# The run-out of the retention chain: other banks for the turned heads, and the older tile's scaling ahead of the newer tile's sums

## The chip, the cores and the metric

The kernel runs on one core of a Trainium2 chip. The metric is the device time of one execution in microseconds; the profile adds the span from the first to the last instruction and the clock that TensorE was granted (full is 2.4 GHz, half is 1.2 GHz). Engines: PE is TensorE, DVE is VectorE, ACT is ScalarE, POOL is GpSimd, SP issues the DMAs.

## The reference

One Perceiver block over x (16 x 64 x 256), in float32, in three residual stages:

```
x = x + cross_attention(layernorm(x), ctx_2048, mask)       # 16 heads, 1601 context rows, int8-like linears
x = x + retention(layernorm(x))
x = x + experts(layernorm(x))                               # 16 experts, top 4, and a shared one
```

The change lies in the second stage:

```
Q, K = xpos(X @ W_Q), xpos(X @ W_K);  V = X @ W_V            # 16 heads of 16
Y  = ((Q @ K^T) * D) @ V                                     # D: causal decay for each head
Yn = (Y - mean_head(Y)) / sqrt(var_head(Y) + eps) * gn_weight + gn_bias
out = (silu(X @ W_G) * Yn) @ W_O
```

and its neighbour is the third: routing logits from the layer-normed result, and the shared expert's gate, up and down products, then a loop over the experts' hidden tiles.

## The kernel before

The 1024 tokens are 8 tiles of 128 (`TILES`), two sequences of 64 in a tile. Cross attention goes first and fills some 800 us. `retention_and_experts` then runs stages two and three. Each engine has one written-out order: `steps(...)` goes through 15 steps, and in each step runs its parts in the order given; a part with number b works on tile `step - b`, if there is such a tile. So in one step TensorE works on several tiles at different depths. The order on TensorE in step s is: head_turned(s-5), pair_scores(s-1) for odd tiles, queries_keys(s), ret_values(s-3), ret_v_proj(s), pair_gate(s-1), rotated_turned(s), out_proj(s-5), logits(s-7) (for tile 3 those of tiles 0 to 3 at once), normed_turned(s-6), early_up(s-10), early_down(s-11). The steps 8 to 14, in which no new tile comes in, are the run-out.

The engines hand over by semaphores that only count up. `need(engine, name, t)` waits until `name` has been counted t + 1 times, that is for tile t. The life of a tile t behind its scores:

- VectorE, decay_first and decay_rest (`ret_scores`, line 1344): the masked scores of a pair of tiles times the decay, out of four banks `bank_j`; the count is `ret_ready`, 16 when all is done.
- TensorE, ret_values (line 1210): 16 small products for each half of the tile, 64 instructions in the profile, into `bank_z` (`kv_proj` in the profile).
- VectorE, head_sums (1356) and centred (1360): mean of each head, and Y minus mean, out of `bank_z`; count `yc_done`.
- ScalarE, squared (1499); VectorE, square_sums (1365); GpSimd, head_roots (1555, 1557): one over the root of the variance; count `gn_root`.
- VectorE, head_normed (1369): times that root; count `h_ready`.
- TensorE, head_turned (1222): two transposes, into `bank_z` too; count `h_turned`.
- ScalarE, head_out (1504): group-norm weight and bias on the way out of `bank_z`; count `ht_affine`.
- VectorE, gated (1374); TensorE, out_proj (1231) into `scores2`; VectorE, residual (1378) and moments (1382, 1384); GpSimd, row_root; VectorE, normed (1389); TensorE, normed_turned (1241) into `chain`; ScalarE, normed_out (1510, 1512); GpSimd, low_part (`x_low`, 1569); TensorE, logits (1251).
- early_up and early_down (1263, 1275) are the shared expert's first products, on the banks `turned0`, `turned1` and on the four `bank_j`.

Since `bank_z` holds both the products of ret_values and the turned heads, they take turns: ret_values(t) waits for head_out(t-2), and head_turned(t) waits for centred(t+1).

The names of the banks in the profile: `bank_a` is `turned0` and `turned1`, `bank_z` is `kv_proj`, `bank_v` is `chain`, `bank_j` is `scores0`, `scores1`, `scores2` and `attn_out`. `ht` lies in `ret_q_blocks`, `ysq` and `xn` in `rotated`, `x3s` in `ret_k_t`.

Of the kernel before, what the change touches and what calls it, by code (L numbers as in the profile page):

```python
# [10 lines left out]
ACT = mybir.ActivationFunctionType  # L11
AX = mybir.AxisListType

P = 128
# [5 lines left out]
TILES = B * N // P  # L20
# [981 lines left out]
def retention_and_experts(nc, ph, sb, sem, ev, need, hold, bank_s, bank_t, bank_x, bank_c, bank_o, ident_f,  # L1002
# [50 lines left out]
    def lane_sb(name, shape, dt=F32, n=TILES):  # L1053
        return [sb(ph, f"{name}{t}", shape, dt) for t in range(n)]

    def flat(ap):
        return ap.rearrange("p h d -> p (h d)")
# [8 lines left out]
    yc = lane_sb("retained", [P, H, D])  # L1066
# [7 lines left out]
    ht = [r[:, 0].rearrange("p s b n -> p s (b n)") for r in rqb]  # L1074
# [6 lines left out]
    gst = lane_sb("gn_stats", [P, 4, H])  # L1081
    bank_a, bank_z, bank_v = bank_t, bank_x, bank_c
    bank_j = [bank_s[0], bank_s[1], bank_s[2], bank_o]

    sg = [sb(ph, f"silu{n}", [P, 512]) for n in range(2)]
    su = [sb(ph, f"gated{n}", [P, 512]) for n in range(2)]
# [13 lines left out]
    def expert_loop(e, body):  # L1100
        with e.Fori(1, (JT - 1) // 2) as r:
            body(2 * r + 1, 1, r)
            body(2 * r + 2, 0, r + 1)

    def steps(*parts):

        for step in range(STEPS):
            for behind, part in parts:
                if 0 <= step - behind < TILES:
                    part(step - behind)  # L1110
# [28 lines left out]
    def tensor(pe, front):  # L1139
# [60 lines left out]
        def ret_values(t):  # L1200
            pe.wait_ge(ev("ret_ready"), 4 * (t // 2) + 4)
            need(pe, "rv_ready", t)
            if t >= 2:
                need(pe, "ht_affine", t - 2)
            elif t:
                need(pe, "yc_done", t - 1)
            for h in range(H):
                for s in range(2):
                    r = slice(s * N, (s + 1) * N)
                    mm = pe.matmul(bank_z[r, h * D:(h + 1) * D],  # L1210
                                   ret[t // 2 % 2][r, h % HH // 2, t % 2, h // HH, (h % 2) * N:(h % 2 + 1) * N],
                                   rv[t][r, h * D:(h + 1) * D], start=True, stop=True)
            mm.then_inc(ev("yr_done"), 1)

        def head_turned(t):
            need(pe, "h_ready", t)
            if t + 1 < TILES:
                need(pe, "yc_done", t + 1)
            else:
                need(pe, "ht_affine", t - 1)  # L1220
            for k in range(KC):
                mm = pe.transpose(bank_z[:, k * P:(k + 1) * P], flat(yc[t][:, :, :])[:, k * P:(k + 1) * P], ident_f[:, :])
            mm.then_inc(ev("h_turned"), 1)

        def out_proj(t):
# [30 lines left out]
        def up(jn, j, b, n):  # L1256
            pe.wait_ge(s_gu, j + 1)
            cols = slice(n * 512, (n + 1) * 512)
            for g, (bank, free, done) in enumerate(((bank_g, s_sg, s_gd), (bank_u, s_su, s_ud))):
                if not (isinstance(jn, int) and jn == 0):  # L1260
                    pe.wait_ge(free, jn)
                for k, (a, x3, w) in enumerate((a, x3, w) for a in range(KC) for x3, w in ((x3h, 0), (x3h, 1), (x3l, 0))):
                    mm = pe.matmul(bank[:, :], wgu_p[b][:, w, g, a, :], x3[:, a, cols], start=(k == 0), stop=(k == 3 * KC - 1))  # L1263
                mm.then_inc(done, 1)

        def down(jn, j, b, n, p, first, end=False):

            pe.wait_ge(s_al, jn + 1)
            if n == 0:
                pe.wait_ge(s_dp, j + 1)  # L1270
            for q in range(4):
                tt = 4 * n + q
                cols = slice(q * P, (q + 1) * P)
                for k, (acts, w) in enumerate(((ah, 0), (ah, 1), (al, 0))):
                    mm = pe.matmul(bank_y[tt // 2][:, (tt % 2) * C:(tt % 2 + 1) * C], acts[p][:, cols],  # L1275
                                   wdn_p[b][:, w, :], start=(first and tt % 2 == 0 and k == 0), stop=False,
                                   skip_group_check=True)
                if end and q == 1:
                    mm.then_inc(ev("third_bank_done"), 1)
            mm.then_inc(s_dn, 1)  # L1280

        def shared_up(q):
            j, n = SEQ[q]
            need(pe, "x3l_ready", 4 * n + 3)
            up(q, j, j % 2, n)

        def shared_down(q):
            j, n = SEQ[q]
            down(q, j, j % 2, n, q % 2, j == 0)

        def early_up(t):
            if t < EARLY:
                shared_up(t)

        def early_down(t):
            if t < EARLY:
                shared_down(t)

        def body(j, b, r):
# [10 lines left out]
        for q in range(EARLY, len(SEQ)):  # L1310
            if q == len(SEQ) - 1:
                pe.wait_ge(ev("cw_ready"), 1)
                for n in range(NB):
                    for a in range(4):
                        mm = pe.transpose(bank_w[n][0:E, a * P:(a + 1) * P], cw[:, 4 * n + a, :], ident_f[:, :])
# [7 lines left out]
    def vector(dve, front):  # L1323
# [126 lines left out]
        def weigh():  # L1450
# [2 lines left out]
            dve.tensor_tensor(cw[:, :, :], cw[:, :, :], by_tile(rr[:, 1, :]), ALU.mult).then_inc(ev("cw_ready"), 1)  # L1453

        steps((2, decay_rest), (4, square_sums), (11, early_product), (5, gated), (11, early_low), (1, decay_first), (6, normed),
              (0, rotate), (0, front), (3, head_sums), (3, centred), (4, head_normed), (5, residual), (5, moments))
        route()
        for q in range(EARLY, len(SEQ)):
            if q == len(SEQ) - 1:
# [19 lines left out]
    def scalar(act, front):  # L1479
        def rotated_out(t):  # L1480
            need(act, "qk_turned", t)
            for b in range(2):
                act.activation(rqb[t][:, :, :, b, :], bank_a[t % 2][:, 0:C].rearrange("p (k s n) -> p k s n", k=KC, s=2),
                               ACT.Identity, scale=group[:, b:b + 1])
            act.activation(flat(rkt[t][:, :, :]), bank_a[t % 2][:, C:2 * C], ACT.Copy).then_inc(ev("rk_ready"), 1)

        def ret_v_out(t):
            need(act, "v_done", t)
            act.activation(rv[t][:, :], bank_v[:, 0:C], ACT.Copy).then_inc(ev("rv_ready"), 1)

        def gate_out(t):
            if t % 2:
                return
            need(act, "gate_done", t // 2)
            act.activation(flat(gt[t // 2][:, :, :]), bank_j[0][:, :], ACT.Silu).then_inc(ev("gate_ready"), 1)

        def squared(t):
            need(act, "yc_done", t)
            act.activation(ysq[t][:, :, :], yc[t][:, :, :], ACT.Square).then_inc(ev("ysq_ready"), 1)

        def head_out(t):
            need(act, "h_turned", t)
            for k in range(KC):
                ins = act.activation(ht[t][:, k, :], bank_z[:, k * P:(k + 1) * P], ACT.Identity, bias=gnb[:, k:k + 1],
                                     scale=gnw[:, k:k + 1])
            ins.then_inc(ev("ht_affine"), 1)

        def normed_out(t):
            need(act, "xn3_turned", t)
            act.activation(flat(x3s[t][:, :, :]), bank_v[:, 0:C], ACT.Copy).then_inc(ev("x3s_ready"), 1)  # L1510
            need(act, "x3s_ready", t)
            act.activation(x3h[:, :, t * P:(t + 1) * P], x3s[t][:, :, :], ACT.Copy).then_inc(ev("x3h_ready"), 1)

        def silu(jn, p):
            act.wait_ge(s_gd, jn + 1)
            if not (isinstance(jn, int) and jn < 2):
                act.wait_ge(s_su, jn - 1)
            act.activation(sg[p][:, :], bank_g[:, :], ACT.Silu).then_inc(s_sg, 1)

        def high(jn, p, weighed):  # L1520
            if weighed:
                act.wait_ge(s_aw, jn + 1 - NS)
            else:
                act.wait_ge(s_su, jn + 1)
            if not (isinstance(jn, int) and jn < 2):
                act.wait_ge(s_dn, jn - 1)
            act.activation(ah[p][:, :], su[p][:, :], ACT.Copy).then_inc(s_ah, 1)  # L1527

        def early_silu(t):
            if t < EARLY:  # L1530
                silu(t, t % 2)

        def early_high(t):
            if t < EARLY:
                high(t, t % 2, False)

        def body(j, b, r):
            for n in range(NB):
                silu(NB * j + n, n)
                high(NB * j + n, n, True)  # L1540

        steps((5, head_out), (11, early_high), (0, ret_v_out), (1, gate_out), (0, front), (3, squared), (0, rotated_out),
              (6, normed_out), (10, early_silu))
        act.wait_ge(s_rt, 2)
        act.activation(es[:, :, :], es[:, :, :], ACT.Exp).then_inc(ev("rt_exp"), 1)
        for q in range(EARLY, len(SEQ)):
            silu(q, q % 2)
            high(q, q % 2, False)
        expert_loop(act, body)
# [107 lines left out]
```

## Time and profile before

| what | value |
|---|---|
| median of 3 runs | 1114.6 us (1113.16 to 1117.05) |
| the profiled execution: its time | 1115.77 us |
| its span | 1114.0 us |
| mean granted clock of TensorE | 0.975 |
| TensorE (PE) busy | 94% |
| VectorE (DVE) busy | 62% |
| ScalarE (ACT) busy | 56% |
| GpSimd (POOL) busy | 35% |

Shares are of the whole span. The stages differ: the part of this kernel that the change touches is the stretch from about 855 to 902 us, and the expert loop follows it. In a time line, a line is one instruction or a run of like ones: start, how long they took from the first to the last, engine, line of the kernel, operation, what it writes and reads, and in brackets how long the engine had been idle and which engine's result ended that.

### The profile page before, as it was taken

Reading aid. Unit: us, or ns where it says so; the run is one execution under the profiler, and the core shown is the slowest. Engines: PE = TensorE matmul, PEld = TensorE weight load, DVE = VectorE, ACT = ScalarE, POOL = GpSimd, SP = SyncE. Lnnn points to the kernel's source line nnn. Section 1 sums busy time; section 2 is a strip of 40 time slices with the busy share of each in tenths; the row PEclk is TensorE's granted clock in tenths of the full one; section 3 lists DMA queues with packets and bytes.
Section 4 is the critical chain, followed back from the end, with each engine's and each line's share of the span. In section 5 each row is a group of like instructions: output and inputs, shape, how many; then the busy total and the mean of one; then the engine's idle time right before and its main releaser. Section 6 shows DMA issues by size and latency. Waiting matters only on the chain. (4 is left out here: it accounts for less than half of the span.)

```text
span 1114.0 us, 30421 instructions
## 1 busy us (share of the span) xinstructions
PE 1048.9 (94%) x11938; PEld 915.0 (82%) x11938; DVE 696.0 (62%) x1849; ACT 626.2 (56%) x1229; POOL 395.3 (35%) x416
## 2 busy tenths in 40 slices
PE   3799999999999999999999999998889889999998
PEld 2679889898898888988889888896667778888887
DVE  6755666666766666666676666666567454555555
ACT  1546776767667777667777677776423232222322
POOL 5233252332523415234152341500325534444431
PEclk9869999999999999999999999999999699999999
DMA  5222130330303303023030330202200005333331
GB/s 169 56 75 65 28 90 4 88 81 16 91 15 83 76 16 95 16 77 81 16 91 16 80 77 16 67 2 70 63 2 2 1 3 133 114 117 99 108 122 57
DMA packets 37761, 69.01 MB, mean 62 GB/s; under 512 B 4848, under 2 KB 29168, under 8 KB 37632
## 3 DMA queue, kind: packets, MB, share of 16 engines
q1 hardware_dynamic: 37632, 67.23, 21.9%
q8 instruction: 88, 1.44, 0.5%
q14 instruction: 41, 0.34, 0.1%
HBM read 66.11 MB, written 1.11 MB: 60 GB/s over the span
## 5 line engine op out<-in xcount | busy, mean ns | idle before, releaser
L929 DVE CUSTOM_DVE_ANT_0 probs<-scores,mask 128x384 f32<-128x384 f32 (+1 forms) x384 | 200.5, 572 | 138.4 <-PE attn_out L705 77.0
L726 PE MATMUL turned<-ident_f,probs 128*128 128x128 f32 (+1 forms) x1664 | 235.0, 279 | 14.9 <-ACT probs_t L862 8.6
L853 ACT ACTIVATE probs<-probs,neg_max 128x1601 f32<-128x1601 f32 x128 | 208.4, 1629 | 13.9 <-DVE neg_max L937 13.8
L726 PEld LDWEIGHTS turned<-ident_f,probs 128*128 128x128 f32 (+1 forms) x1664 | 184.1, 141 | 29.7 <-ACT probs_t L862 9.5
L862 ACT ACTIVATE probs_t<-turned 128x512 f32<-128x512 f32 x376 | 167.4, 482 | 17.0 <-PE turned L726 17.0
L656 POOL TENSOR_TENSOR out_masked<-out_copied,group 128x512 f32<-128x512 f32 x32 | 33.3, 1041 | 289.6 <-ACT out_copied L869 289.6
L1263 PE MATMUL turned<-x_high,wgu_parts 128*128 128x512 f32 x400 | 127.7, 401 | 1.5 <-POOL wgu_parts L1042 0.9
L184 POOL TENSOR_TENSOR ctx_parts<-ctx_raw,ctx_parts 128x768 fp32r<-128x768 f32 x64 | 115.0, 1797 | 5.1
L943 DVE COPY probs_t<-turned 128x512 f32<-128x512 f32 x136 | 93.7, 689 | 18.1 <-PE turned L726 16.6
L1527 ACT ACTIVATE acts_high<-gated 128x512 fp32r<-128x512 f32 x50 | 31.6, 632 | 110.5 <-DVE gated L1416 102.2
L705 PE MATMUL scores<-keys_hi,queries 32*128 32x384 f32 (+1 forms) x768 | 87.5, 403 | 4.8 <-DVE neg_max_chunks L929 2.5
L1263 PEld LDWEIGHTS turned<-x_high,wgu_parts 128*128 128x128 f32 x400 | 72.9, 192 | 15.5 <-issue 1.2
L210 PE MATMUL kv_proj<-ctx_parts,w_kv 128*128 128x384 f32 x384 | 84.9, 357 | 0.5 <-DVE swo_b L363 0.5
L182 POOL CAST ctx_parts<-ctx_raw 128x768 fp32r<-128x768 f32 x64 | 54.8, 857 | 86.0 <-PE kv_proj L221 51.8
L221 PE MATMUL kv_proj<-w_kv,ctx_parts 128*128 128x256 f32 (+1 forms) x630 | 84.6, 282 | 0.0
L210 PE MATMUL chain<-ctx_parts,w_kv 128*128 128x384 f32 (+1 forms) x360 | 83.2, 366 | 0.0
L221 PEld LDWEIGHTS kv_proj<-w_kv,ctx_parts 128*128 128x128 f32 (+1 forms) x630 | 81.1, 181 | 1.8
L221 PE MATMUL chain<-w_kv,ctx_parts 128*128 128x256 f32 x618 | 82.5, 283 | 0.0
L705 PE MATMUL attn_out<-keys_hi,queries 32*128 32x384 f32 (+1 forms) x256 | 82.3, 401 | 0.0
L221 PEld LDWEIGHTS chain<-w_kv,ctx_parts 128*128 128x128 f32 x618 | 80.5, 189 | 0.1
L1263 PE MATMUL turned<-x_low,wgu_parts 128*128 128x512 f32 x200 | 79.8, 399 | 0.0
L929 DVE CUSTOM_DVE_ANT_0 probs<-attn_out,mask 128x384 f32<-128x384 f32 (+1 forms) x128 | 72.9, 570 | 0.0
(228 smaller groups left out, 1990.1 us busy)
## 6 DMA issues: line engine op xcount, KB each, us to landing
ctx_raw<-in_ctx_t SPq DMA_DIRECT2D x48, 384.0 KB, 3.3
mask<-in_mask SPq DMA_DIRECT2D x32, 400.2 KB, 6.4
ctx_raw<-in_ctx_t SPq DMA_DIRECT2D x16, 450.0 KB, 3.8
wgu<-in_w_gu SPq DMA_DIRECT2D x25, 256.0 KB, 3.8
combine_rows<-combine_rows SPq DMA_DIRECT2D x20, 256.0 KB, 3.7
wdn<-in_w_dn SPq DMA_DIRECT2D x25, 128.0 KB, 3.7
combine_rows<-combine_rows SPq DMA_DIRECT2D x4, 448.0 KB, 3.8
combine_rows<-combine_rows SPq DMA_DIRECT2D x4, 384.0 KB, 3.6
```

The costliest lines, as they stand in the source:

```text
L182: pool.tensor_copy(cx[c][:, 0], raw[c % 2][:, :, 0:CM[c]]).then_inc(s_hi, 1)
L184: pool.tensor_tensor(cx[c][:, 1], raw[c % 2][:, :, 0:CM[c]], cx[c][:, 0].bitcast(F32), ALU.subtract).then_inc(s_split, 1)
L210: mm = pe.matmul(bank[:, 0:CM[c]], w_kv[:, 0, h, a, m * P:(m + 1) * P], cx[c][:, z, a, :], start=(k == 0), stop=(k == 3 * KC - 1))
L221: mm = pe.matmul(bank[0:rows, C * h:C * (h + 1)], cx[c][:, z, a, at:at + rows], w_kv[:, 1, w, a, :], start=(k == 0), stop=(k == 3 * KC - 1))
L656: pool.tensor_tensor(om[:, :, :, :], oc[m][:, :, :, :], group[:, :].unsqueeze(1).unsqueeze(3).to_broadcast([P, 4, 2, N]), ALU.mult).then_i ...
L705: mm = pe.matmul(bank_4[j][:, 0:CM[c]], qb[s][r, m, z].rearrange("p h n -> p (h n)"), keys_part[r, m, cols], start=(k == 0), stop=(k == 2))
L726: mm = pe.transpose(bank_t[g % 2][0:rows, q * P:(q + 1) * P], sm[(u // 4) % 2][u % 4][:, lt * P:lt * P + rows], ident_f[:, :])
L853: act.activation(sm[m][j][:, :], sm[m][j][:, :], ACT.Exp, bias=nmin[:, m, j:j + 1], scale=-1.0, accum_out=sums[s][:, 4 * m + j:4 * m + j + ...
L862: act.activation(pt[u % 2][0:rows, 4 * g:4 * g + k, :], bank_t[g % 2][0:rows, 0:k * P].rearrange("p (t n) -> p t n", t=k), ACT.Copy).then_ ...
L929: dve.tensor_tensor_reduce(out=sm[m][j][:, CO[c]:CO[c] + CH[c]], in0=bank_4[j][:, 0:CH[c]], in1=mk[s][:, CO[c]:CO[c] + CH[c]], scale=-1.0, ...
L943: dve.tensor_copy(pt[u % 2][:, 4 * g:4 * g + 4, :], bank_t[g % 2][:, :].rearrange("p (t n) -> p t n", t=4)).then_inc(s_td, 1)
L1263: mm = pe.matmul(bank[:, :], wgu_p[b][:, w, g, a, :], x3[:, a, cols], start=(k == 0), stop=(k == 3 * KC - 1))
```

## The change

A list `bank_h` names the bank of each tile's turned head: tiles 0 to 2, 6 and 7 keep `bank_z`, tiles 3 and 4 use the first bank of the projections, tile 5 the second bank of the scores. The waits follow: ret_values(t) waits for head_out(t-2) only where that head lies in `bank_z`, otherwise for centred(t-1); head_turned(3) waits for rotated_out(6), head_turned(4) for head_out(3), head_turned(5) for the last decay. The two early products of the shared expert wait for the heads that lie in their banks. On VectorE head_normed moves ahead of head_sums and centred within a step.

```diff
+    bank_h = [bank_z] * 3 + [bank_a[0], bank_a[0], bank_j[1], bank_z, bank_z]
@@ ret_values
-            if t >= 2:
+            if t >= 2 and bank_h[t - 2] is bank_z:
                 need(pe, "ht_affine", t - 2)
             elif t:
                 need(pe, "yc_done", t - 1)
@@ head_turned
             need(pe, "h_ready", t)
-            if t + 1 < TILES:
+            if t == 3:
+                need(pe, "rk_ready", 6)
+            elif t == 5:
+                pe.wait_ge(ev("ret_ready"), 2 * TILES)
+            elif t + 1 < TILES and t != 4:
                 need(pe, "yc_done", t + 1)
             else:
                 need(pe, "ht_affine", t - 1)
             for k in range(KC):
-                mm = pe.transpose(bank_z[:, k * P:(k + 1) * P], flat(yc[t][:, :, :])[:, k * P:(k + 1) * P], ident_f[:, :])
+                mm = pe.transpose(bank_h[t][:, k * P:(k + 1) * P], flat(yc[t][:, :, :])[:, k * P:(k + 1) * P], ident_f[:, :])
@@ early_up, early_down
             if t < EARLY:
+                need(pe, "ht_affine", t + 4)
                 shared_up(t)
...
             if t < EARLY:
+                need(pe, "ht_affine", t + 5)
                 shared_down(t)
@@ vector
         steps((2, decay_rest), (4, square_sums), (11, early_product), (5, gated), (11, early_low), (1, decay_first), (6, normed),
-              (0, rotate), (0, front), (3, head_sums), (3, centred), (4, head_normed), (5, residual), (5, moments))
+              (0, rotate), (0, front), (4, head_normed), (3, head_sums), (3, centred), (5, residual), (5, moments))
@@ head_out, on ScalarE
-                ins = act.activation(ht[t][:, k, :], bank_z[:, k * P:(k + 1) * P], ACT.Identity, bias=gnb[:, k:k + 1],
+                ins = act.activation(ht[t][:, k, :], bank_h[t][:, k * P:(k + 1) * P], ACT.Identity, bias=gnb[:, k:k + 1],
```

## Rows read from the trace of the kernel before

**Rows 1.** The page: busy time, share of the span, instructions of TensorE.
```profile
PE 1048.9 (94%) x11938; PEld 915.0 (82%) x11938; DVE 696.0 (62%) x1849; ACT 626.2 (56%) x1229; POOL 395.3 (35%) x416
```

**Rows 2.** Stretches: length, each engine's busy time, granted clock, DMA share, GB/s.
```profile
862.00:866.00 4.00, 1.21 (x28) 0.97 (x30) 3.89 (x9) 1.54 (x4) 1.75 (x6) 1.00 0.00 0
866.00:867.00 1.00, 1.00 (x28) 1.00 (x27) 0.16 (x1) 0.00 (x0) 1.00 (x1) 0.61 0.08 16
886.00:887.00 1.00, 0.94 (x4) 0.45 (x2) 0.27 (x1) 0.02 (x1) 0.00 (x0) 0.65 0.00 0
803.00:806.00 3.00, 0.61 (x4) 0.13 (x2) 2.83 (x6) 1.31 (x3) 1.51 (x3) 1.00 0.44 124
920.00:1114.00 194.00, 187.41 (x1065) 163.07 (x1063) 107.27 (x136) 54.04 (x88) 75.11 (x84) 1.00 0.36 108
```

**Rows 3.** Time line of TensorE (start, us, what, idle before), 858 to 887 us.
```profile
858.58 2.04 PE L1210 MATMUL kv_proj<-ret_v,ret_scores 64*64 64x16 f32 x64 [0.30 <-ACT ret_q_blocks L1504]
860.55 1.13 PE L1231 MATMUL scores<-mask,ret_q_blocks 128*128 128x256 f32 x4
861.52 0.38 PE L1241 MATMUL chain<-ident_f,rotated 128*128 128x128 f32 x2
863.03 0.44 PE L1222 MATMUL kv_proj<-ident_f,retained 128*128 128x128 f32 x2 [1.14 <-DVE retained L1369]
865.23 2.81 PE L1210 MATMUL kv_proj<-ret_v,ret_scores 64*64 64x16 f32 x64 [1.75 <-DVE ret_scores L1344]
867.97 2.07 PE L1231 MATMUL scores<-mask,ret_q_blocks 128*128 128x256 f32 x4
869.83 0.63 PE L1241 MATMUL chain<-ident_f,rotated 128*128 128x128 f32 x2
870.26 0.63 PE L1222 MATMUL kv_proj<-ident_f,retained 128*128 128x128 f32 x2
872.17 3.60 PE L1210 MATMUL kv_proj<-ret_v,ret_scores 64*64 64x16 f32 x64 [1.28 <-ACT ret_q_blocks L1504]
875.70 2.07 PE L1231 MATMUL scores<-mask,ret_q_blocks 128*128 128x256 f32 x4
877.57 3.43 PE L1251 MATMUL attn_out<-mask,ret_k_t 128*128 128x16 f32 x16
...
881.16 1.20 PE L1263 MATMUL turned<-x_high,wgu_parts 128*128 128x512 f32 x2
...
886.43 0.52 PE L1222 MATMUL kv_proj<-ident_f,retained 128*128 128x128 f32 x2
```

**Rows 4.** Time line of VectorE, 853 to 877 us.
```profile
853.97 0.94 DVE L1369 TENSOR_TENSOR retained<-retained,gn_stats 128x256 f32<-128x256 f32 x1
...
861.12 0.42 DVE L1360 SCALAR_TENSOR_TENSOR retained<-gn_stats,kv_proj 128x256 f32<-128x256 f32 x1
862.04 0.94 DVE L1369 TENSOR_TENSOR retained<-retained,gn_stats 128x256 f32<-128x256 f32 x1 [0.50 <-POOL gn_stats L1557]
862.90 0.41 DVE L1378 TENSOR_TENSOR o_all<-o_all,scores 128x256 f32<-128x256 f32 x1
...
864.49 0.68 DVE L1344 TENSOR_TENSOR ret_scores<-attn_out,values 128x512 f32<-128x512 f32 x1
865.09 0.41 DVE L1365 TENSOR_REDUCE gn_stats<-rotated 128x16 f32<-128x256 f32 x1
...
876.61 0.42 DVE L1369 TENSOR_TENSOR retained<-retained,gn_stats 128x256 f32<-128x256 f32 x1
```

**Rows 5.** Time line of ScalarE: head_out of tile 4.
```profile
863.51 0.81 ACT L1504 ACTIVATE ret_q_blocks<-kv_proj,mask 128x128 f32<-128x128 f32 x2 [0.74 <-PE kv_proj L1222]
```

**Rows 6.** Time line of GpSimd: two roots of the head variance, and a low part.
```profile
859.10 2.90 POOL L1557 TENSOR_TENSOR gn_stats<-gn_stats,power 128x16 f32<-128x16 f32 x1
861.97 0.72 POOL L1569 TENSOR_TENSOR x_low<-ret_k_t,x_high 128x256 fp32r<-128x256 f32 x1
...
865.98 2.94 POOL L1557 TENSOR_TENSOR gn_stats<-gn_stats,power 128x16 f32<-128x16 f32 x1
```

## The prediction

> **What bounds the kernel now.** I read the busy shares of the page first, then busy time and granted clock by stretch, then the time line of each engine over the last third of the retention chain. TensorE is busy 1048.9 of the 1114.0 us [rows 1], and in the expert loop behind the chain 187.41 of 194 us [rows 2], so the end moves by what TensorE loses or gains ahead of the loop. The run-out is the place where it loses: between 862 and 866 us it works 1.21 us in 4, and then its granted clock falls from full (2.4 GHz) to half (1.2 GHz): the stretch 866 to 867 has 0.61, which puts the fall at 866.2 us; 886 to 887 has 0.65, so the return is at 886.7 us [rows 2].
>
> On TensorE's time line [rows 3] the reader is to see starts, what ended the gap before each, and the pieces that follow each other without a gap. Name the steps by the loop of `steps`. Step 8: ret_values(5) at 858.58, gap 0.30 ended by ScalarE's head_out (`ret_q_blocks`). Step 9: head_turned(4) at 863.03, gap 1.14 ended by VectorE's head_normed; ret_values(6) at 865.23, gap 1.75 ended by the decayed scores (`ret_scores`), not by head_out. Step 10: head_turned(5) at 870.26; ret_values(7) at 872.17, gap 1.28 ended by head_out(5). From there TensorE has no gap up to head_turned(6) at 886.43, and nearly all of that is at half clock.
>
> **Part 1, the banks.** The edit takes head_turned(3), (4) to `turned0` and head_turned(5) to `scores1`, so that ret_values(5), (6) and (7) wait for centred(t-1) in place of head_out(t-2). No instruction is added to any engine: two transposes and two affine copies for each head stay. Of the three waits, the gaps say what they are worth: 0.30 at ret_values(5); nothing at ret_values(6), whose last wait is the decay; at most 1.28 at ret_values(7) [rows 3]. Together at most 1.58 us.
>
> The new waits are long met on these rows. head_turned(3) waits for rotated_out(6), two steps older than its own step; head_turned(4) for head_out(3), two rows of ScalarE ahead of head_out(4) at 863.51 [rows 5]; head_turned(5) for the last decay, which ends at 865.17 [rows 4], five us ahead of it. early_up(0) at 881.16 waits for head_out(4), done at 864.3 by its row; early_up(1) and early_down(0) of step 11 for head_out(5), which ended the wait of ret_values(7) at 872.1 [rows 3, 5]. Cost zero. If one were late, early_up(0), normed_turned and all heads behind it in TensorE's order would wait with it; the spare time is over 8 us.
>
> **Part 2, VectorE's order.** head_normed(t) now goes ahead of head_sums(t+1) and centred(t+1). It needs GpSimd's root of tile t, and whatever VectorE has idle until then it no longer fills with the sums. The root ends at 862.00 and 868.92 for tiles 4 and 5 [rows 6], start plus duration. Step by step:
> - Steps 4 to 6: the root is there, or late by some tenths; what moves is centred, by 0.4 to 0.6 us, and its readers there have spare time. Zero, at most 0.1.
> - Step 7: head_normed(3) runs 853.97 to 854.91 as before, since it starts as soon as its root is there [rows 4]; head_sums(4) and centred(4) take about 0.42 each behind it and end at 855.7. ScalarE's square and then rotated_out(7) and the scores of the last pair are about 0.15 us late. This leaves of ret_values(5)'s 0.30 about half: it starts near 858.4.
> - Step 8: before, centred(5) ran 861.12 to 861.54, in front of head_normed(4) at 862.04 [rows 4]. VectorE now sits idle to 862.04, scales for 0.94 us, and the sums and centring end at 863.77: centred(5) is 2.2 us late. residual(3), before at 862.90, starts at 863.7, and everything behind it in order, moments(3) and the two decays of step 9, is 0.8 us late. The last decay ends at 865.97, not 865.17 [rows 4].
> - Step 9: head_turned(4) still starts at 863.03, since its head is scaled at the same time. ret_values(6) starts at 866.05 and not 865.23: **plus 0.82**, with nothing on TensorE to fill it. The gap in front of it grows from 1.75 to 2.6 us. square_sums(5), which ran at 865.09, goes to 865.9; the root (0.23 and 2.94 us and hand-over) ends at 869.62; head_normed(5) ends by 870.6, head_sums(6) and centred(6) by 871.4.
>
> **The sum on TensorE.** From ret_values(6) on I put TensorE's pieces one behind another, at half clock, with the spacings of [rows 3]: ret_values 3.53 (872.17 to 875.70), out_proj 1.86 (867.97 to 869.83), normed_turned 0.43, head_turned 0.5 to 0.63. 866.05 + 3.5 + 1.86 + 0.43 + 0.6 = 872.4 to 872.5. head_turned(5) would start at 871.9, later than its head is scaled (870.6), and centred(6) is done at 871.4. So ret_values(7) is no longer held by a semaphore but by TensorE's own order, and starts at about 872.5 and not 872.17: **plus 0.3**. The 1.28 us gap is filled, and what fills it is the late start and 0.8 us of ret_values(6) that ran at full clock before and runs at half clock now. Behind it nothing has a gap up to early_up(0): 881.16 becomes 881.5, head_turned(6) 886.43 becomes 886.75. VectorE's path there has room: root(6) ends near 876.8, centred(7) near 878.6, and nothing on TensorE asks for them before 886.7. Everything behind 886.4 is the same work in the same order and shifts by the same amount.
>
> Bounds of what no row shows: the cost of the reordering on TensorE is 0 (if the decays were not held up, the gain is 0.30 + 1.28 = 1.6 us) to 2.2 us (if all of centred(5)'s delay came through); I take 0.82 for the start of ret_values(6), as that is what the chain of residual, moments and decays gives.
>
> Of head_normed's two durations, 0.94 where GpSimd's low_part (`x_low`) runs beside it (started 861.97, 0.72 us) and 0.42 elsewhere [rows 4, 6], I take 0.94 for steps 8 and 9. The Trainium skill (SBUF — State Buffer, "SBUF: two separate sides") says that a VectorE operation with two inputs in SBUF and a GpSimd operation that reads SBUF shut each other out for a whole instruction; by that rule the scaling ends about 0.3 us after low_part wherever both start together, as here (862.69 and 862.98), and the sums now stand behind that block. With 0.42 in its place the start of ret_values(6) would be late by 0.3 only, and the sum would be minus 0.2.
>
> **The clock** is the larger unknown. It fell behind 1.21 us of work in 4 (the stretch 862 to 866 in [rows 2]); the change makes that stretch no fuller, since head_turned(4) stays and ret_values(6) comes later. It did not fall inside 803 to 806, with 0.61 us of work in 3 [rows 2]. It came back 5.5 us after early_up(0) began [rows 2, 3]. The forecast leaves both ends as they are.
> The Trainium skill (TensorE: Matmul & The Clock Gate, "What's actually happening") has it that the throttled clock is the default and that only recent activity of TensorE lifts it; by that rule a longer gap speaks against this change, and the trace agrees so far as the fall follows the thin stretch.
>
> **Time.** The profiled execution took 1115.77 us with a span of 1114.0; it is 1.2 us over the median of the three runs shown, 1114.6. 1115.77 + 0.3 = 1116.1 on its own scale, 1114.9 on that of the median. 0.3%, or 3.3 us, is what a measurement of this kernel can tell from no change.
>
> **The rivals.**
> - *The clock stays up, or falls so late that it hardly matters.* Then from 866.05 on with full-clock spacings (858.58 to 861.52 in [rows 3]): ret_values(6) 1.97, out_proj 0.97, normed_turned 0.4; head_turned(5) waits for VectorE to 870.6; ret_values(7) from 871.5 to 873.5; out_proj(5) waits for its gated head to 873.9; logits (half of 3.43) to 876.6; early_up(0) waits for low_part(3) to 877.1 and takes half of 5.27: 879.8 in place of 886.43. Minus 6.6 us: 1108.0. For it: the clock survived 803 to 806. Against: the thin stretch gets thinner. 0.2. A smaller form, the return in the middle of early_up(0), saves about half its remaining length, 1 to 2 us: 1113. 0.1.
> - *The order costs nothing.* VectorE had idle time enough, the decays are not late, ret_values(5) and (7) give their 1.6 us: 1113.0. For it: both gaps ended by head_out. Against: the idle time lies ahead of head_normed(4), not behind it. 0.1.
> - *Slower.* One mechanism: the sums behind the root hold up the decays, TensorE's gap ahead of ret_values(6) becomes 2.6 us, and the clock that falls there does not return by the end of early_up(0) but only through early_up(1). That decides if the return is put off past 887. It costs the 0.3, the other half of an out_proj (0.97) and of an early_up (2.64, half of 5.27): 3.9 us, 1118.5. For it: the return at 886.7 was only just at the end of early_up(0). Against: early_up(0) is unchanged, 5.3 us without a gap. 0.15.
> - *The change does not do what it says*, in that ret_values(6) and (7) are still held by something else, is what the forecast says in part: the head's bank was the last wait in two of three places, worth 1.6 us, and this is used up. 0.45 for the forecast.
>
> Faster by over 0.3%: the first rival, 0.2. Slower: 0.15. Within: 0.45 + 0.1 + 0.1 = 0.65. The range goes from just over the first rival to the slower one, 1108.5 to 1118.5; the forecast's own with the unknown costs is 1113.0 to 1116.8 (minus 1.6, plus 2.2 with rounding).
>
> **What would show it.** In the changed kernel's time line: head_normed(4) before head_sums(5), the latter near 862.9; the last decay ending near 866.0; ret_values(6) with a gap of about 2.6 us ended by `ret_scores`; ret_values(7) without a gap; early_up(0) near 881.5, at a granted clock of 0.5; head_turned(6) near 886.75. The forecast is wrong if the stretch 867 to 880 has a clock near 1.00, if the return moves by more than 2 us, or if head_sums(5) is not late and the decays end near 865.2.

## The result and the profile after

| | median | range | runs |
|---|---|---|---|
| kernel before, beside the change | 1117.0 us | 1113.2 to 1118.4 | 5 |
| changed kernel | 1110.5 us | 1109.2 to 1111.2 | 5 |
| ratio | 0.9954 | 0.9934 to 0.9974 (95%) | |

The change is faster by 0.46%; forecast was no measurable change (1114.9 us, range 1108.5 to 1118.5). The profiled execution took 1110.1 us with a span of 1108.3 us and a mean granted clock of 0.983, where the kernel before had 1114.0 us and 0.975. In a second series of the same kernel (e5, nine executions) the ratio was 0.9963 [0.9947, 0.9979].

The time line of TensorE of the changed kernel (start, us, what, idle before), which answers to [rows 3]:

```profile
858.28 2.04 PE L1211 MATMUL kv_proj<-ret_v,ret_scores 64*64 64x16 f32 x64
860.34 1.10 PE L1236 MATMUL scores<-mask,ret_q_blocks 128*128 128x256 f32 x4
861.27 0.38 PE L1246 MATMUL chain<-ident_f,rotated 128*128 128x128 f32 x2
863.11 0.44 PE L1227 MATMUL turned<-ident_f,retained 128*128 128x128 f32 x2 [1.46 <-DVE retained L1376]
866.10 3.60 PE L1211 MATMUL kv_proj<-ret_v,ret_scores 64*64 64x16 f32 x64 [2.54 <-DVE ret_scores L1351]
869.62 2.07 PE L1236 MATMUL scores<-mask,ret_q_blocks 128*128 128x256 f32 x4
871.49 0.63 PE L1246 MATMUL chain<-ident_f,rotated 128*128 128x128 f32 x2
871.92 0.63 PE L1227 MATMUL scores<-ident_f,retained 128*128 128x128 f32 x2
872.48 2.11 PE L1211 MATMUL kv_proj<-ret_v,ret_scores 64*64 64x16 f32 x64
874.52 1.13 PE L1236 MATMUL scores<-mask,ret_q_blocks 128*128 128x256 f32 x4
875.49 1.85 PE L1256 MATMUL attn_out<-mask,ret_k_t 128*128 128x16 f32 x16
877.19 0.41 PE L1246 MATMUL chain<-ident_f,rotated 128*128 128x128 f32 x2
878.09 0.70 PE L1268 MATMUL turned<-x_high,wgu_parts 128*128 128x512 f32 x2 [0.49 <-issue]
...
880.96 0.38 PE L1227 MATMUL kv_proj<-ident_f,retained 128*128 128x128 f32 x2
```

Up to 872.5 us it is the schedule that was worked out: ret_values(6) at 866.10 (forecast 866.05) behind a gap of 2.54 us ended by the decayed scores, head_turned(5) at 871.92 (871.9), ret_values(7) at 872.48 (872.5) with no gap. Then the lines take half as long as forecast: ret_values(7) 2.11 us and not 3.60, the logits 1.85 and not 3.43. The stretches say why (length, busy times, granted clock, DMA share, GB/s; they answer to [rows 2]):

```profile
865.00:866.00 1.00, 0.00 (x0) 0.00 (x0) 1.00 (x3) 0.71 (x3) 0.80 (x2) 0.92 0.00 0
866.00:872.00 6.00, 5.90 (x71) 5.40 (x72) 2.98 (x8) 0.42 (x1) 3.86 (x3) 0.50 0.01 3
872.00:873.00 1.00, 1.00 (x19) 0.67 (x17) 0.93 (x4) 0.81 (x3) 0.01 (x1) 0.67 0.00 0
873.00:896.00 23.00, 18.45 (x160) 15.94 (x156) 11.74 (x26) 7.94 (x19) 12.29 (x16) 1.00 0.00 1
896.00:897.00 1.00, 0.37 (x3) 0.27 (x2) 0.58 (x2) 1.00 (x1) 0.73 (x1) 0.78 0.00 0
```

The clock falls at 865.8, nearly as before (866.2), but is back at 872.7 and not at 886.7. VectorE's time line, which answers to [rows 4]:

```profile
862.12 0.94 DVE L1376 TENSOR_TENSOR retained<-retained,gn_stats 128x256 f32<-128x256 f32 x1 [1.56 <-POOL gn_stats L1564]
862.98 0.41 DVE L1363 TENSOR_REDUCE gn_stats<-kv_proj 128x16 f32<-128x256 f32 x1
863.43 0.42 DVE L1367 SCALAR_TENSOR_TENSOR retained<-gn_stats,kv_proj 128x256 f32<-128x256 f32 x1
863.76 0.41 DVE L1385 TENSOR_TENSOR o_all<-o_all,scores 128x256 f32<-128x256 f32 x1
...
865.36 0.68 DVE L1351 TENSOR_TENSOR ret_scores<-attn_out,values 128x512 f32<-128x512 f32 x1
865.96 0.41 DVE L1372 TENSOR_REDUCE gn_stats<-rotated 128x16 f32<-128x256 f32 x1
```

**Where the time went.** head_turned(6) goes from 886.43 to 880.96, minus 5.5 us. The third product of the shared expert, behind the last logits, goes from 902.44 to 896.84, minus 5.6. There the clock falls once more (0.78 in 896 to 897), and the third down product starts only 4.2 us sooner (908.22, 904.03). Behind that, where the expert loop begins, the kernel before waits twice and the changed kernel does not (the first two lines are before, the third, the same product as the second, is after):

```profile
926.68 0.50 PE L1275 MATMUL scores<-wdn_parts,acts_high 128*128 128x256 f32 x2 [0.43 <-DVE acts_low L1399]
929.21 0.73 PE L1263 MATMUL turned<-x_high,wgu_parts 128*128 128x512 f32 x2 [0.85 <-POOL wgu_parts L1042]
923.54 0.73 PE L1268 MATMUL turned<-x_high,wgu_parts 128*128 128x512 f32 x2
```

That makes minus 5.7 us, the difference between the spans. But the last 1.5 us of it can't be put down to the change: the second of these waits is 0.85 us in the traces of before and e9, 0.17 to 0.23 us in twelve others, e5 with the changed kernel among them, and absent in those of the change and e14; the first is there in six of the sixteen traces. So the traces show some 4.2 us for the clock, about what the ratios say (4.1 us in e5, 5.1 us here).

### The profile page after: what moved, and what is told of

Same layout as the page of the kernel before. It is cut to its first block and busy times, and to the rows that moved or that the text cites. A ratio compares the mean times of both kernels' runs of the same rounds, so it can differ in the third digit from the quotient of the medians.

```text
span 1108.3 us, 30422 instructions
## 1 busy us (share of the span) xinstructions
PE 1044.5 (94%) x11938; PEld 912.2 (82%) x11938; DVE 699.2 (63%) x1849; ACT 626.6 (57%) x1229; POOL 396.4 (36%) x416
```

## Experiments

Every kernel was timed beside the kernel before on the same chip. Since the time of one kernel goes roughly with its mean granted clock (executions of the kernel before: 0.974 to 0.981, 1109 to 1120 us), the table counts how many executions had a mean clock of 0.980 or more. The count is a guide and not the time: e7 and e8 have the same count and different ratios. It also takes in half-clock stretches that no edit touches: between 805 and 826 us, ahead of the run-out, there is one in every trace and in eight of the sixteen a second, together 3.4 us in before and the change and about 10 us in e1, e9 and e14. A profile is one execution of these. The ratios belong to four chips (e1 to e4, e5 to e8, e9 to e12, e13 and e14), each with its own executions of the kernel before.

| run | banks | VectorE's order | added | ratio to before [95%] | clock 0.980 up |
|---|---|---|---|---|---|
| before | old | old | | 1 | 2 of 31, 1 of 32, 1 of 28, 1 of 19 |
| change | new | new | | 0.9954 [0.9934, 0.9974] | 5 of 5 |
| e5 | new | new | | 0.9963 [0.9947, 0.9979] | 8 of 9 |
| e1 | new | old | | 0.9991 [0.9973, 1.0008] | 0 of 10 |
| e2 | old | new | | 0.9995 [0.9975, 1.0014] | 5 of 10 |
| e4 | new, gap restored | new | | 0.9994 [0.9978, 1.0011] | 2 of 10 |
| e3 | old | old | one product in step 10 | 1.0003 [0.9981, 1.0024] | 2 of 10 |
| e9 | new | old | 0.8 us on VectorE | 0.9954 [0.9935, 0.9972] | 9 of 10 |
| e14 | new | old | 0.4 us on VectorE | 0.9979 [0.9953, 1.0006] | 4 of 10 |
| e13 | new | new | 0.8 us on VectorE | 0.9977 [0.9950, 1.0004] | 5 of 10 |
| e10 | new | old | decays early | 0.9975 [0.9957, 0.9993] | 2 of 10 |
| e11 | new | new | decays early | 0.9975 [0.9957, 0.9993] | 0 of 10 |
| e6 | old | old | step 9 filled | 0.9986 [0.9971, 1.0001] | 5 of 10 |
| e7 | new | new | step 9 filled | 0.9987 [0.9968, 1.0005] | 8 of 10 |
| e8 | new | old | step 9 filled | 0.9961 [0.9946, 0.9976] | 8 of 10 |
| e12 | new | old | decays early, gaps filled | 0.9946 [0.9923, 0.9970] | 7 of 7 |

### Each half of the change alone, and the gap (e1 to e4)

e1 takes the changed kernel and puts the old order back; e2 takes the kernel before and changes the order alone, which is the same edit the other way round:

```diff
-              (0, rotate), (0, front), (4, head_normed), (3, head_sums), (3, centred), (5, residual), (5, moments))
+              (0, rotate), (0, front), (3, head_sums), (3, centred), (4, head_normed), (5, residual), (5, moments))
```

> The new banks and their waits, with the old order on VectorE (sums of the newer tile first). Theory G (TensorE's work between the fall of the clock and early_up(0) has no gap any more, and that lets the clock return near 873 us instead of 887): ret_values(6) starts at 865.2, ret_values(7) right behind head_turned(5) near 870.9, the clock is back by 873 to 875, and the time is 5 to 7.5 us under the kernel before, 1 us or so better than the full change. Theory L (chance: the return of the clock has nothing to do with the gap): clock at 0.50 to about 886, and the time 1 to 1.6 us under before. Theory O (VectorE's order does it): like before within 1 us.

> The old bank for all turned heads, with the new order on VectorE. Theory G: the gap ahead of ret_values(7), ended by head_out(5), is still there, so the clock stays at half to 887 or so, ret_values(6) starts near 866.1, ret_values(7) near 873.7: 1 to 2 us slower than before. Theory O (the order does it): the clock returns near 873 as in the changed kernel, 4 to 6 us faster than before. Theory L: either, by chance.

e3 is the kernel before with one product ahead of ret_values(7); e4 is the change with the wait for head_out(5) put back there:

```diff
         def ret_values(t):
+            if t == 7:
+                pe.matmul(bank_a[1][:, 0:256], xnt[0][:, 0, :], wr[:, 0, 0:256], start=True, stop=True)
```

```diff
-            if t >= 2 and bank_h[t - 2] is bank_z:
+            if t == 7 or t >= 2 and bank_h[t - 2] is bank_z:
                 need(pe, "ht_affine", t - 2)
```

> The kernel before, with one added product of 128 x 256 (result unused, into turned1) on TensorE between head_turned(5) and ret_values(7), about 1 us at half clock, where before there is a gap of 1.28 us. Nothing else changes, ret_values(7) still starts near 872.2. Theory G: the clock comes back near 873 and the time falls by 4.5 to 6.5 us though work was added. Theory L or O: no change within 0.5 us, clock at half to 887.

> The changed kernel, but ret_values(7) waits for head_out(5) again, as before the change. That opens a gap of about 1.3 us between head_turned(5) at 871.9 and ret_values(7) at 873.8. Theory G: the clock stays at half to about 887, the time is 6 to 8 us over the changed kernel, that is 1 to 2 us over the kernel before. Theory L: the clock returns near 873 as in the changed kernel, and the time is about 1.2 us over the changed kernel.

Neither half is worth anything that can be told from nothing: 0.9991 and 0.9995. The first theory, that the gap alone held the clock down, falls with e1 and e3. In the trace of e1, ret_values(7) stands right behind head_turned(5) (873.71 behind 873.14), TensorE works without a gap, and the clock is at half all the same until 885.7, late in early_up(0); e3 put work into the gap (0.43 us of it stayed) and had the same spread as before (8 of 10 executions under 0.980), although its one profiled execution was a short one, 1108.3 us, with the clock back at 871.1. The stretches of e1:

```profile
868.00:869.00 1.00, 1.00 (x32) 1.00 (x34) 0.85 (x3) 0.00 (x0) 0.56 (x2) 0.84 0.00 0
869.00:885.00 16.00, 16.00 (x136) 14.28 (x135) 6.70 (x16) 3.13 (x8) 11.99 (x12) 0.50 0.01 3
885.00:886.00 1.00, 1.00 (x4) 0.82 (x3) 0.00 (x0) 0.36 (x1) 0.58 (x1) 0.63 0.00 0
```

With the new order and the gap left in, the trace shows something else. e2:

```profile
867.00:868.00 1.00, 0.65 (x12) 0.65 (x14) 1.00 (x4) 0.00 (x0) 0.43 (x2) 0.65 0.00 0
868.00:874.00 6.00, 5.81 (x64) 4.90 (x62) 2.92 (x7) 0.97 (x3) 3.64 (x3) 0.50 0.01 3
874.00:875.00 1.00, 0.00 (x0) 0.00 (x0) 0.40 (x2) 0.94 (x3) 0.60 (x2) 0.94 0.00 0
877.00:878.00 1.00, 1.00 (x8) 0.86 (x5) 0.00 (x0) 0.00 (x0) 1.00 (x1) 0.77 0.00 0
878.00:884.00 6.00, 6.00 (x25) 5.45 (x24) 2.94 (x7) 1.22 (x3) 3.44 (x6) 0.50 0.01 3
```

and its TensorE there:

```profile
873.17 0.64 PE L1222 MATMUL kv_proj<-ident_f,retained 128*128 128x128 f32 x2
875.09 2.04 PE L1210 MATMUL kv_proj<-ret_v,ret_scores 64*64 64x16 f32 x64 [1.28 <-ACT ret_q_blocks L1504]
```

The clock is back at 874.1 as in the change, but in the middle of the gap that the old bank leaves (1.28 us), and falls again at 877.5, behind the gap and the narrow products (16 columns) of ret_values(7). e4 shows the same pair: back at 873.5, down again at 876.9, up at 883.7. So in these traces the order brings the early return, and the banks keep it: without the gap the second fall does not come. That explains why the two halves are worth nothing measurable by themselves and 0.4 to 0.5% together; it rests on one trace each of e1, e2 and e4 and two of the change.

### Fillings that should keep the clock up (e5 to e8)

e6 (before), e7 (change) and e8 (banks with the old order) get unused products in the two gaps of step 9; n is 2 and 3, 3 and 5, 3 and 3:

```diff
         def head_turned(t):
+            if t == 4:
+                filler(n, 256)          # n unused products of 128 x 256 into turned1
             need(pe, "h_ready", t)
...
         def ret_values(t):
+            if t == 6:
+                filler(n, 256)
```

> The changed kernel once more, beside the kernel before on the same chip, with more rounds. The four experiments so far showed that the time of one and the same kernel goes with the mean granted clock (0.974 to 0.983, 1108 to 1119 us). Theory C (the change moves how often the clock returns early): 5 us under before again, nearly every run with a clock of 0.980 to 0.983. Theory L (the first five runs were lucky): median within 2 us of before, clocks spread over 0.974 to 0.983 as before.

> The kernel before, with unused 128 x 256 products on TensorE in the two gaps of step 9 (two ahead of head_turned(4), three ahead of ret_values(6), 0.49 us each at full clock, into turned1). If the clock's fall near 866 us is what costs the run-out its time, then the clock stays at 1.00 there, ret_values(6) starts at the same time as before, early_up(0) near 877 in place of 881.2, head_turned(6) near 880, and the time falls by 5 to 7 us, with little spread between runs. If the fall has another cause, nothing changes, or 1 us is lost.

> The changed kernel, with the same unused products in its two gaps (three ahead of head_turned(4), five ahead of ret_values(6)). Clock theory: the fall near 866 is gone; head_turned(6) near 880 and not 881, the time 1 to 2 us under the changed kernel's best runs and 6 to 8 under before, with little spread. It should be equal to the kernel before with the same filling within 1.5 us, since at full clock VectorE's chain of root, scaling and sums sets the pace in both.

> New banks, old order on VectorE, and the unused products in the gaps (three and three). Clock theory: no fall near 866; ret_values(6) near 865.2, ret_values(7) about 1 us sooner than in the changed kernel with filling, so 0 to 1 us faster than it. If the banks are worth anything at a full clock, this is the fastest of the three filled kernels; if not, equal to the kernel before with filling.

e5 settles that the gain is the change's: 0.9963 again, 8 of 9 executions at 0.980 or more against 1 of 32. The fillings did what was expected up to 870 us and not behind it, and their times missed: 5 to 7 us were expected of e6 and 6 to 8 of e7, and by the ratios they gave 1.6 and 1.5. In e6 the fall at 866 is gone, but the clock falls at 875.9 instead, behind the gaps ahead of head_turned(5) and ret_values(7):

```profile
860.00:875.00 15.00, 11.44 (x237) 9.47 (x239) 11.15 (x26) 5.40 (x15) 10.09 (x12) 1.00 0.01 2
876.00:886.00 10.00, 10.00 (x48) 8.83 (x46) 3.03 (x7) 1.81 (x4) 7.84 (x7) 0.50 0.01 2
```

In e7 it falls at 871.3, behind gaps of 1.39 and 0.45 us, and in e8 at 873.4, behind one of 1.39 us:

```profile
872.00:881.00 9.00, 9.00 (x49) 8.12 (x48) 3.69 (x9) 1.24 (x4) 6.27 (x8) 0.50 0.01 3
874.00:880.00 6.00, 6.00 (x25) 5.43 (x25) 2.19 (x5) 1.22 (x3) 4.23 (x6) 0.50 0.00 0
```

In all three a fall prevented in one place was put off to the next thin stretch. e8 is ahead of e6 (0.9961 against 0.9986), and as was expected of it ahead of e7 (0.9987), though its interval overlaps with both. What made it so is open: VectorE's new order makes work late in e7 that now runs at full clock, but e8's trace also has 3.4 us less at half clock (873.4 to 880.2) than those of e7 (871.3 to 881.5) and e6 (875.9 to 886.2). So with the clock up until 870 us no gain of the order is seen any more (e7 is not ahead of e8); that the banks gain there is likely and not shown.

### Is it the order, or the late start that it causes? (e9 to e14)

e9 leaves the old order and makes the last two decays late by useless sums on VectorE, e14 by half as much, e13 adds the same to the full change. e10 and e11 take away what makes ret_values(6) late, with the old and the new order. By the traces the 0.8 us of sums made it 0.66 us late: it starts 2.19 us behind head_turned(4) in e1, 2.55 in e14, 2.85 in e9, 2.99 in the change and 3.64 in e13.

```diff
         def decay_rest(t):
+            if t == 7:                  # e9, e13; e14 has one sum of 18 heads
+                dve.tensor_tensor(rb[0][:, 0:26, :], rb[1][:, 0:26, :], rb[1][:, 0:26, :], ALU.add)
+                dve.tensor_tensor(rb[0][:, 26:32, :], rb[1][:, 26:32, :], rb[1][:, 26:32, :], ALU.add)
             pair_decay(t, (1, 3))
```

```diff
         def decay_first(t):
-            pair_decay(t, (0, 2))
+            pair_decay(t, (0, 2, 1, 3) if t == TILES - 1 else (0, 2))
...
         def decay_rest(t):
-            pair_decay(t, (1, 3))
+            if t < TILES - 1:
+                pair_decay(t, (1, 3))
```

> The new banks with the old order on VectorE (as the run with the banks alone), plus two useless sums on VectorE (about 0.8 us together) ahead of the last two decays, so that ret_values(6) starts as late behind head_turned(4) as in the full change. Theory D (what VectorE's new order gives is the late start of ret_values(6): the clock falls ahead of it, and the wide products behind it run in one piece and bring the clock back near 873): the clock returns 7 us after its fall and stays up, as in both traces of the change, and the time is 4 us under before though 0.8 us of work was added. Theory R (the order matters by itself, through head_normed or the later sums): as the banks alone, clock at half for 17 us or more, 1 us or less under before.

> The new banks, the old order, and the last pair's four decays all in step 8 (before, two of them wait for step 9). VectorE has 1.5 us idle there. ret_values(6) then waits for centred(5) and stands right behind head_turned(4): about 864.0 and not 865.2, and TensorE's second gap goes. By gaps alone: ret_values(7) near 870.9 or sooner, 1 to 2 us under the banks alone. If the thinner gap also keeps the clock from falling, 5 us or more under before; if it only moves the fall, 2 to 3 us.

> The full change with all four decays of the last pair in step 8. The decays fill the idle time ahead of head_normed(4) (1.56 us in the changed kernel). ret_values(6) then waits for centred(5), 863.9, in place of 866.1, gap 0.4 instead of 2.54 us. If the gain of the full change came from its late ret_values(6) (theory D), this loses it again: clock at half for 13 us or more in most runs, no better than 2 us under before. If late work is just late (theory R, or the clock does not matter), it is 1 to 2 us faster than the change.

> The full change plus the 0.8 us of useless VectorE work ahead of the last two decays: ret_values(6) starts 3.4 us behind the end of head_turned(4) and not 2.5. Theory A (any late start will do, once the fall is ahead of ret_values(6)): clock back 7 us after the fall, time 0.8 to 1 us over the change, 3.5 to 4 under before. Theory P (the start has to hit a place): the early return is lost in most runs, clock at 0.974 to 0.978, 0 to 2 us slower than before.

> New banks, old order, and about 0.4 us of useless VectorE work ahead of the last two decays. In the traces of the banks alone the clock fell 0.8 us behind the start of ret_values(6), with 0.8 us of delay 0.1 us behind it; here it would be 0.4 us. Theory A and P alike: between the two, 2 to 4 us under before, runs at 0.980 or more and runs at 0.975 side by side. If the early return needs the fall ahead of ret_values(6) or at its start, it is like the banks alone, 1 us under before.

e9 is the plainest answer: useless work on VectorE makes the banks alone faster, from 0.9991 to 0.9954, the ratio of the full change, with the old order in place. Its profiled execution was the longest of its ten (1115.2 us, median 1111.4); the trace is read for the place of the clock alone. Much of the excess lies ahead of the edit: the clock was at half from 808.4 to 815.2 and from 822.1 to 825.5 us there, in the change only from 807.8 to 811.2, so that head_turned(4) starts at 866.86 and not 863.11. TensorE and the clock in its trace:

```profile
866.86 0.44 PE L1227 MATMUL turned<-ident_f,retained 128*128 128x128 f32 x2 [1.45 <-DVE retained L1379]
869.71 3.51 PE L1211 MATMUL kv_proj<-ret_v,ret_scores 64*64 64x16 f32 x64 [2.42 <-DVE ret_scores L1351]
873.15 2.07 PE L1236 MATMUL scores<-mask,ret_q_blocks 128*128 128x256 f32 x4
875.02 0.63 PE L1246 MATMUL chain<-ident_f,rotated 128*128 128x128 f32 x2
875.45 0.63 PE L1227 MATMUL scores<-ident_f,retained 128*128 128x128 f32 x2
```

```profile
869.00:870.00 1.00, 0.29 (x8) 0.29 (x9) 1.00 (x4) 0.00 (x0) 0.09 (x1) 0.92 0.00 0
870.00:876.00 6.00, 6.00 (x70) 5.17 (x68) 2.52 (x7) 0.73 (x2) 3.86 (x3) 0.50 0.01 3
876.00:877.00 1.00, 1.00 (x25) 0.99 (x26) 0.63 (x3) 0.97 (x4) 0.33 (x2) 0.66 0.00 0
```

e11 is the counterpart: the new order, but with ret_values(6) only 0.3 us behind the end of head_turned(4); the ratio is 0.9975, and no execution of ten reaches 0.980. Its interval overlaps with the change's, so the loss in time is not certain, but the count of clocks is clear. e10 has the same ratio with the old order, 2.8 us under before where 2 to 3 was expected if the fall only moved: once the decays are early, no difference of the order is seen. The clock of e11 fell at 864.7, and it was at half to 885.2:

```profile
865.00:885.00 20.00, 19.20 (x167) 16.67 (x167) 8.96 (x23) 5.17 (x14) 13.05 (x14) 0.50 0.01 2
```

Later is not simply better: with 0.8 us of sums on top of the full change (e13) five of ten executions are under 0.980, its profiled one among them, which had no early return; with half the delay (e14) six of ten are, though its profiled one had it. The traces can be laid out by the place of the fall against the start of ret_values(6), with each trace one execution:

| trace | fall minus start of ret_values(6) | return |
|---|---|---|
| e10, e13, e11 | -1.0, -0.9, -0.8 us | 886.5, 886.7, 885.2 |
| change, e5, e2 | -0.3, -0.2, -0.1 us | 872.7, 873.9, 874.1 |
| e9, e14 | +0.1, +0.2 us | 876.7, 875.4 |
| e1, before | +0.8, +1.0 us | 885.7, 886.7 |

In the five of the middle rows the clock came back 0.1 to 0.8 us behind the end of the three wide pieces (128 and 256 columns), out_proj(4), normed_turned(3) and head_turned(5), which had run in one piece with the narrow products of ret_values(6) ahead of them. The filled runs are left out. Two traces do not fit these rows, so the place alone does not decide. In e4 the fall lies 3.1 us ahead of ret_values(6), beyond the first row, and the clock returned behind the wide pieces all the same, at 873.5. In e3 it lies 0.7 us behind the start, as in e1, and the clock was back at 871.1; what e3 has more is the added product of 128 x 256, 1.06 us, right behind the three:

```profile
869.32 1.06 PE L1202 MATMUL turned<-values,qt_all 128*128 128x256 f32 x2
870.81 2.15 PE L1216 MATMUL kv_proj<-ret_v,ret_scores 64*64 64x16 f32 x64 [0.43 <-ACT ret_q_blocks L1510]
```

That the early return hangs on when the wide pieces run is a reading made from these traces; it is argued and not shown. Why it is this place is not settled; in the two series of the change 13 of 14 executions had a mean clock of 0.980 or more.

### A version that beats both (e12)

New banks, old order, the early decays of e10, and unused products in the gaps that are left:

```diff
+            if t in (4, 5):             # head_turned
+                filler(3, 256)
...
+            if t == 7:                  # normed_turned
+                filler(1, 256, bank_z)
...
+            if t == 7:                  # logits
+                filler(1, 128, bank_z)
...
+            if q == EARLY:              # ahead of shared_up(2)
+                filler(1, 256, bank_z)
```

> Candidate for a kernel better than both: new banks, old order, early decays, and unused products on TensorE in the gaps that are left (three ahead of head_turned(4) and of head_turned(5), one each ahead of normed_turned(7), logits(7) and the third product of the shared expert). With no gap over 0.5 us from 858 to 880 the clock stays at 1.00 there; head_turned(6) near 879, 7 us sooner than before. 7 to 9 us under before and 3 us under the change, with a mean clock of 0.985 or more. If the clock falls all the same, as it did at 873 with only the first two gaps filled, it is about 5 us under before.

It is 0.9946 [0.9923, 0.9970], 1109.2 us against 1116.5, the lowest median of all, with every execution at 0.982 or more; the interval overlaps with the change's. The clock is full from 860 to 875, head_turned(6) is at 879.7, and the fall near 897 is gone. One fall is left in the run-out, inside early_up(0):

```profile
860.00:875.00 15.00, 12.86 (x178) 10.81 (x177) 9.68 (x24) 4.83 (x13) 11.46 (x12) 1.00 0.01 3
875.00:879.00 4.00, 3.72 (x10) 2.98 (x11) 1.70 (x5) 0.86 (x2) 2.23 (x5) 0.61 0.00 0
897.00:903.00 6.00, 6.00 (x31) 4.77 (x30) 4.42 (x30) 2.80 (x4) 1.91 (x2) 1.00 0.01 3
```

By the ratio it gives 6 us, between the 7 to 9 that were expected without a fall and the 5 with one. Against e10, which is the same kernel without the fillings (0.9975), they are worth some 3 us; the intervals overlap.

## Why the prediction was wrong, step by step

- **Part 1, the banks**: right. ret_values(5) starts 0.3 us sooner (forecast about half of that), ret_values(7) has no gap. The banks alone measured 0.9991, 1 us, within the 0 to 1.6 us allowed, and not to be told from nothing.
- **Part 2, the order**: right in place and size. head_sums(5) at 862.98 (forecast 862.9), last decay to 866.04 (865.97), gap ahead of ret_values(6) 2.54 us (2.6), head_normed 0.94 us beside low_part in steps 8 to 10. The trace agrees with the Trainium skill's rule (SBUF — State Buffer, "SBUF: two separate sides") that a VectorE operation with two inputs in SBUF and a GpSimd operation that reads SBUF shut each other out: in step 8 the two start at 862.12 and 862.05, the scaling ends at 863.06 and low_part at 862.77. In step 10 of the kernel before, where low_part (875.61 to 876.33) was over before the scaling began at 876.61, the scaling took 0.42 us [rows 4].
- **The sum on TensorE**: right to 0.1 us as far as 872.5.
- **The clock: this step failed**, in the sentence "The forecast leaves both ends as they are". The fall stayed (865.8 for 866.2), the return went from 886.7 to 872.7. What follows it at full clock is worth 5.5 us at head_turned(6), and some 4 us in the end. An early return was listed only as a small form of the first rival, the return in the middle of early_up(0), with 0.1 and 1 to 2 us. That it could come ahead of early_up(0), and by the very delay that was booked as a loss of 0.8 us, was not seen. The reasoning that a longer gap speaks against the change asked only what brings the clock down, not what brings it back. That the clock "survived 803 to 806", the argument for the first rival, was a misreading as well: the thin stretch went on to 808, and the clock fell at 808.2, in the same trace (lines below).
- **The return's closeness to early_up(0)** was taken for a cause: since the clock came back 5.5 us after it began, that product seemed to be needed. The page TensorE: Matmul & The Clock Gate of the Trainium skill ("What's actually happening") says that recent activity lifts the throttle; in the change and in e9 other pieces of TensorE did it. In e1, 14 us of work without a gap, from the fall at 868.7 to early_up(0) at 882.7, did not. So the traces agree with it in that the clock came back behind work, but being busy alone did not decide when.
- **The slower rival** (the clock returns later than early_up(0)) was seen in no trace. "The order costs nothing" was wrong too: it makes ret_values(6) 0.8 us late.
- **The base**: the kernel before had 1114.6 us over three executions and 1116 to 1117 over 19 to 32 in the later runs. The forecast was tied to 1114.6. Against the 1117.0 us measured beside it the change gained 6.5 us by the medians and 5.1 by the ratio, more than the 4.1 us between 1114.6 and 1110.5.

The kernel before, from the stretch that was said to be survived to the fall behind it:

```profile
803.00:808.00 5.00, 1.31 (x15) 0.60 (x13) 2.87 (x6) 2.42 (x6) 1.51 (x3) 1.00 0.45 143
808.00:809.00 1.00, 1.00 (x48) 1.00 (x55) 0.00 (x0) 0.00 (x0) 0.00 (x0) 0.59 0.00 0
```

## What to carry to other kernels

Where a granted clock falls and returns inside the stretch that is changed, add up the pieces twice, once at either level, and give the return of the clock a case of its own: here a delay of 0.8 us and a freed wait, worth nothing measurable each, were worth 4 to 5 us together, as they moved that return by 14 us. Test such a gain by making the suspected cause alone, with useless work if need be, and count mean clocks over ten executions and not one trace. Look for waits and half-clock stretches that differ from one execution to the next before the difference of two traces is put down to a change. A gain of this kind is narrow: with 0.65 us more delay (e13) or 0.4 us less (e14) about half of the executions were under 0.980. Early decays with TensorE's gaps filled (e12) reached the same time with all of seven executions at 0.982 or more; filling two gaps alone (e6, e7) did not.

## What the runs showed of the hardware

- In e1 the clock stayed at 1.2 GHz from 868.7 to 885.7 us while TensorE had no gap at all, though out_proj(4), normed_turned(3) and head_turned(5) ran in it from 870.9 to 873.8; in the change the same three ran from 869.6 to 872.6, and 2.4 GHz was back at 872.7.
- One and the same kernel, the one before, took 1109 to 1120 us over the four chips, and 1109.5 to 1119.0 on one of them alone, with mean clocks of 0.974 to 0.981; such a spread hides a change of 0.4% from single runs: e3's profiled execution took 1108.3 us, its median 1116.2.
